# Three looped rounds written out with constant waits, and one broadcast copy split in two

## What was changed

The loop over the three rounds is now a loop of Python: each engine's program holds the round three times, and every wait and address in it is a constant. The steps and their order stay. The copy into `Qx` is made in two halves of eight heads, each with a signal of its own, and the first two `key` steps wait for one half each. The helper that counts VectorE's waits on itself is now made once for each round.

```diff
             for step in sections["pro"]:
                 do("pro", 0, step)
-            copy_of_b = eng.alloc_register()
-            with eng.Fori(0, B - 1) as b:
-                for n, step in enumerate(sections["body"]):
-                    if n % 8 == 0:
-
-                        eng.reg_mov(copy_of_b, b)
-                        batch = eng.snap(copy_of_b, min_val=0, max_val=B - 2)
-                    do("body", batch, step)
+            for b in range(B - 1):
+                for step in sections["body"]:
+                    do("body", b, step)
             for step in sections["epi"]:
                 do("epi", B - 1, step)
...
                 q = Qx[k % 2]
-                if n == 0:
-                    pe.wait_ge(ev("shiftT"), X + 1)
+                if n < 2:
+                    pe.wait_ge(ev("shiftT"), 2 * X + n + 1)
...
-                    dve.tensor_copy(Qx[k % 2][RS:P], nmT[RS:P].to_broadcast([P - RS, H, P])).then_inc(ev("shiftT"), 1)
+                    for n in range(2):
+                        dve.tensor_copy(Qx[k % 2][RS:P, 8 * n:8 * n + 8], nmT[RS:P].to_broadcast([P - RS, H // 2, P])).then_inc(ev("shiftT"), 1)
...
-                own = owns_[sec]
+                own = owns_.setdefault((sec, b), None)
                 if own is None:
-                    own = owns_[sec] = Own(dve, ev(f"d_{sec}"), b * N_OWN[sec] if sec == "body" else 0)
+                    own = owns_[sec, b] = Own(dve, ev(f"d_{sec}"), b * N_OWN[sec] if sec == "body" else 0)
```

More of the change, by code:

```diff
@@ L1278, in do @@
                     second_step(own, sec, b, kind, r, k)
-            owns_ = dict.fromkeys(("pro", "body", "epi"))
+            owns_ = {}
             dve.wait_ge(s_first, len(urgent) * 16)
@@ L1299, in _ @@
             go_through(dve, do)
-            assert owns_["body"].n == N_OWN["body"], owns_["body"].n
+            for b in range(B - 1):
+                assert owns_["body", b].n == N_OWN["body"], owns_["body", b].n
             own = Own(dve, ev("d_route"), 0)
```

## The program it belongs to

```python
x = x + cross_attention(layernorm(x), ctx_1024)    # 16 heads, 154 keys, softmax
y = layernorm(x)
h = rmsnorm(y, ln1_w)
q, k, v = h @ Wq + bq, h @ Wk + bk, h @ Wv + bv    # rope and rmsnorm on q and k
out = softmax(causal(q @ k.T / 4)) @ v             # 16 query heads, 4 key/value heads
y1 = y + (out * sigmoid(out @ Wg + bg)) @ Wo + bo
h2 = rmsnorm(y1, ln2_w)
e = argmax(h2 @ Wr + br)                           # one of 8 experts for each token
u = h2 @ W1[e] + b1[e]
y2 = y1 + (u[:512] * sigmoid(u[512:])) @ W2[e] + b2[e]
return x + y2
```

## The kernel as it stood

| what | value |
|---|---|
| measured, median of 3 runs | 1343.03 us (1336.64 to 1346.98) |
| profiled execution | 1340.17 us, span 1338.4 us |
| prologue, 0 to 186 us | PE busy 114.10, DVE 122.05, ACT 36.52 us |
| one round, 434 to 682 us | PE busy 198.31, DVE 171.13, ACT 122.82 us |
| epilogue, 931 to 1055 us | PE busy 111.02, DVE 43.84, ACT 84.36 us |
| routing and experts, 1055 to 1338 us | PE busy 243.79, DVE 120.52, ACT 67.13 us |
| granted TensorE clock, the same four | 0.77, 0.92, 0.95, 0.92 of full speed |

### Profiler output for the unedited kernel

The page is one execution under the profiler, slowest core; times in us unless marked ns, Lnnn a source line. Parts: engine busy times, 40 slices in busy tenths (PEclk is TensorE's granted clock), DMA queues, the critical chain, the costliest instruction groups (busy, mean ns, idle before and its releaser), DMA issues. The chain is left out here.

```text
span 1338.4 us, 25407 instructions
## 1 busy us (share of the span) xinstructions
PE 1070.2 (80%) x6994; PEld 597.0 (45%) x6995; DVE 790.7 (59%) x2093; ACT 557.0 (42%) x849; POOL 461.9 (35%) x626
## 2 busy tenths in 40 slices
PE   3756658888887698888668988875999749999996
PEld 2544533444445344444443544443233326666664
DVE  3687767467766756776756567766333354444442
ACT  0222225555543265656225565642677412222221
POOL 3144343143342423343333143533311113443442
PEclk8778778899987799999878899987999859999998
DMA  6112113123211233231213223224235362222221
GB/s 185 43 40 32 45 29 68 44 56 69 49 44 37 40 59 68 64 71 41 41 35 68 52 49 68 57 55 158 40 90 128 123 235 60 69 67 71 64 69 36
DMA packets 186724, 90.92 MB, mean 68 GB/s; under 512 B 157616, under 2 KB 179632, under 8 KB 186576
## 3 DMA queue, kind: packets, MB, share of 16 engines
q1 hardware_dynamic: 181616, 74.14, 23.1%
q0 software_dynamic: 4992, 15.34, 3.8%
HBM read 37.94 MB, written 13.76 MB: 39 GB/s over the span
## 5 line engine op out<-in xcount | busy, mean ns | idle before, releaser
L998 ACT ACTIVATE E<-ps_u 128x1024 f32<-128x1024 f32 (+1 forms) x384 | 369.3, 989 | 318.4 <-PE ps_u L845 176.2
L862 PE MATMUL ps_o<-E,Va 128*32 128x512 f32 x1152 | 187.8, 635 | 6.5 <-POOL E L647 6.5
L845 PE MATMUL ps_u<-W 97*128 97x512 bf16 x416 | 132.6, 408 | 15.6 <-ACT E L998 9.2
L939 PE MATMUL ps_u<-W,E 128*128 x312 | 142.3, 599 | 0.6 <-DVE E L1356 0.6
L723 PE MATMUL ps_m<-b 128*128 128x256 f32 (+1 forms) x384 | 127.1, 457 | 18.4 <-DVE mx L1158 11.3
L647 POOL TENSOR_SCALAR_AFFINE_SELECT E<-E 128x1024 f32<-128x1024 f32 x64 | 72.0, 1127 | 157.0 <-ACT E L998 157.0
L984 ACT ACTIVATE b<-ps_m 128x256 f32<-128x256 f32 (+1 forms) x128 | 54.0, 438 | 159.1 <-PE ps_m L718 104.9
L613 POOL TENSOR_TENSOR h_rs<-safe_h_rs,minus_half 128x20 f32<-128x20 f32 x32 | 117.8, 3683 | 2.7
L1158 DVE TENSOR_REDUCE mx<-ps_m 128x3 f32<-128x462 f32 x192 | 102.8, 578 | 27.0 <-PE ps_m L772 25.2
L718 PE MATMUL ps_m<-identf,b 128*128 128x128 f32 x320 | 58.3, 290 | 52.8 <-DVE b L1190 31.9
L723 PEld LDWEIGHTS ps_m<-b 128*128 128x128 f32 x384 | 72.0, 204 | 42.3 <-DVE mx L1158 13.5
(11 more groups left out here) (189 smaller groups left out, 1778.6 us busy)
## 6 DMA issues: line engine op xcount, KB each, us to landing
W<-in_L_ffn_W SPq DMA_DIRECT2D x8, 1024.0 KB, 8.4
W<-in_x SPq DMA_DIRECT2D x40, 128.0 KB, 2.3
b<-in_b SPq DMA_DIRECT2D x8, 640.0 KB, 4.2
token_rows<-base SPq DMA_DIRECT2D x32, 128.0 KB, 1.7
token_rows<-h SPq DMA_DIRECT2D x32, 128.0 KB, 1.7
W<-in_L_ffn_W SPq DMA_DIRECT2D x8, 512.0 KB, 8.5
b<-in_xw SPq DMA_DIRECT2D x4, 256.0 KB, 4.6
ctxT<-in_ctxT SPq DMA_DIRECT2D x5, 154.0 KB, 2.4
```

Of the source, the lines that this page charges most:

```text
L845: mm = pe.matmul(dst[:, (g % 2) * 512:(g % 2) * 512 + 512], keys, Qs[n % N_QS][0:RS + 1, HQ * g:HQ * g + HQ].rearrange("p h n -> p (h n)") ...
L862: mm = pe.matmul(ps_o[32 * g:32 * g + 32, :], Va[:, i, g], E[e][:, (g % 2) * 512:(g % 2) * 512 + 512], start=(r == FIRST[n]), stop=(r == l ...
L939: mm = pe.matmul(dst, xT[i][:, k * P:(k + 1) * P], w, start=False, stop=(k == 1), skip_group_check=True)
L998: act.activation(E[e][:, 0:width], ps_u[i][:, 0:width], ACT.Exp).then_inc(rd, 1)
```

## Measured

Run time went down by 3.1%.

The changed kernel takes 1298.2 us (median of 4 runs, 1294.62 to 1303.69), against 1339.84 us for the kernel before beside it: a ratio of 0.9686, 95% interval 0.9628 to 0.9745, or 41.6 us less.

What follows compares the result with a forecast made beforehand. It took the inner rounds, about 745 of 1338 us, as bound by in-order TensorE, 80% busy, waiting for VectorE and ScalarE. 7 + 3 + 4 = 14 us off 1343 gave 1329; it predicted 1328 us, range 1310 to 1342.

Steps and rivals of the forecast that it cites:

- the two jumps: Jumps back between the three inner rounds: VectorE and TensorE stand still together, 2 x 3.3 us, about 7 us gone.
- constant waits: Register arithmetic for waits in the inner rounds: mostly hidden, so removing it gives 3 us over three rounds.
- the split copy: 32x2048 copy in halves: TensorE starts 0.24 us earlier per tile, 8 us at most; VectorE spends 6 us more; counted 4.
- The clock: Granted clock falling as gaps close, together with engines short of instructions: would end at 1350 us; no separate size.
- The other side: Three times the round's code, fetched from memory, starves engines some 0.2 us at many places: 1350 us; over 1% slower 0.06.

## Review

### Why the prediction named the right parts and too small a sum

Forecast were 1328 us, from 7 us for the two jumps, 3 for constant waits and 4 for the split copy (the sum itself gives 1329); measured were 1298.2 us, 41.6 less than before. All three parts act and each was put too low.

**The main cause.** Writing the rounds out is what made the kernel faster: alone it took 1307.1 us against 1337.75 (ratio 0.9784, interval 0.9743 to 0.9825), some 30 of the 41.6 us. It has two halves of about 15 us. With the rounds written out but every wait and address worked out from a register again, the kernel took 1322.4 us; so by the medians 15.3 us left with the jumps back, and 15.3 us more with the register arithmetic.

**Constant waits, forecast 3 us, measured 15.3: the step that failed.** The forecast divided TensorE's idle time before the score matmuls, put down to "issue", by its count: 0.76 us in a round and 0.79 in the epilogue, which has constants already. It took the arithmetic for hidden and sized it from that one pair of rows of one engine. After the change the mean is 0.79 and 0.78 us, unmoved, while the time fell. What had differed was the count, 46 in a round against 35: with registers on TensorE the profile puts waits for ScalarE and VectorE down to "issue" too, and after the change they carry their own names. Most of the arithmetic is hidden indeed. On VectorE, though, 154 of 704 register operations of the kind `FUSED_REGOPS` in the rounds lie mostly outside its busy time, and 13.0 of the 58.1 us of this kind do; one of 131 ns, for an address, fills most of the 0.21 us between two steps that are now 0.04 us apart, while the addition for the wait between them ran hidden. At full clock one tile gained 0.57 us by constants. Over 24 tiles that is an estimate of 13.7 us, near the 15.3 measured. Waits and addresses changed together in every run, so how much each of the two brings is open.

**The jumps back, forecast 7 us.** The direct loss was about right: 5.3 us for two, from the same stretch with and without them. TensorE's sequencer shows the two taken branches with 3.52 us each, and the last one, not taken, with 0.08 us. The Trainium skill, page "Runtime: NRT & Kernel Launch", section "Instruction fetch mechanics", says that a taken branch whose target isn't in the instruction memory has to wait for a fetch from memory. By that rule the trace agrees on TensorE, and on VectorE and ScalarE, whose next instruction comes 2.5 to 3.0 us after the taken branch; on GpSimd and SyncE it comes after 0.3 us. But removing the jumps was worth 15.3 us (ratio 0.9898, interval 0.9859 to 0.9936), and the other 10 us weren't in the sum.

**The clock, forecast as a loss, came as a gain.** The forecast had the granted clock only as a danger: it might fall as the gaps close. It rose. With the same 6994 matmuls TensorE was busy 1070.2 us before and 1051.2 us after. The means of the runs were 0.882 to 0.894 before, 0.893 to 0.900 with the split alone, 0.897 to 0.902 without the jumps but with registers, 0.898 to 0.906 with the written-out rounds alone, 0.899 to 0.905 with both. A fall costs as much as a part of the change: one stretch of 382 matmuls took 54.54 us at 1.00 and 58.89 us at 0.91 in the same run of the kernel before. The page "TensorE: Matmul & The Clock Gate" of the Trainium skill, section "What's actually happening", has the gate in two states, 1.2 and 2.4 GHz; by that rule the trace agrees, as it stands at 0.50 for some 10 us and at 1.00 around it.

What the parts bring at full clock is 24 x 0.26 = 6 us for the split, 24 x 0.57 = 14 for constants and 5 for the jumps, an estimate of 25 in all, so 16 or so of 41.6 are left. The kernel before shows what the clock alone goes with, as its code never changed: its three runs at a mean clock of 0.882 to 0.884 took 1343.8 to 1348.0 us, its four at 0.892 to 0.894 1332.0 to 1335.5. That is 1.0 to 1.3 us for each 0.001 (an estimate: 1.3 by a straight line through its 18 runs, 1.0 by one slope fitted to the runs of all eight kernels, each about its own mean), and the mean over the runs rose from 0.889 to 0.9025 with the whole change: 14 to 18 us. Still no run holds the clock fixed while the code changes, so this share is argued, not shown by a run; and part of the gap between the two profiled executions, 2.5 us in the prologue, was luck of the clock. In the mean over the runs the split alone raised the clock from 0.889 to 0.896 and the loss of the jumps alone to 0.900; from there on the ranges overlap. Why it rises is not settled. The cleanest stretch with a fall lies in the first round, before a jump back was taken, after 6 us in which TensorE was busy 4.1.

**The split, forecast 4 us, measured 8.5.** A half was expected to take 0.45 us and takes 0.42; TensorE was expected to start 0.24 us earlier and starts 0.26 earlier. VectorE, counted as 59% busy, was so over the whole span; in the rounds it was busy 68%. Wrong was the deduction: the second half does not cost VectorE 0.2 us but 0.07, since it starts 0.35 us after the first, while that still runs. Alone the split took 1329.25 us against 1337.75 (ratio 0.9935). At full clock it gave 0.26 us a tile, the whole lead and nothing taken back; 24 tiles make 6 us, and the prologue's eight tiles gained nothing by it: with both parts the kernel led the one before by 2.3 us on the first of them, before the first split copy, and by 2.2 on the last.

**The other side, an engine short of instructions, did not come.** The instruction queues moved 1.14 MB after and 1.44 MB before, though the code holds the round three times; that fits a loop which fetches its round anew each time. All runs with the rounds written out were faster than the kernel before.

### What to carry to other kernels

Where five engines hand work to each other many times in a round, a loop whose counter goes into waits and addresses can pay for the arithmetic at many handovers, though most of it is hidden. Before calling it hidden, look on every sequencer for register instructions that lie outside the engine's busy time, and don't judge by the mean of idle time marked "issue" on one engine: its count can hold waits for others. For what a small change is worth, compare a stretch of the same matmuls at the same granted clock: there the kernels with and without the jumps agree to 0.01 us, and two windows of one kernel differed by at most 0.3 us, while a single fall of the clock costs 4. A change that closes gaps of TensorE can bring more than the gaps: here the clock rose with it.

### What the runs showed of the hardware

- Two copies of 32x1024 bf16 in a row on VectorE take 0.42 us each and 0.76 us together; one of 32x2048 takes 0.69 us.
- A taken jump back kept TensorE's sequencer for 3.52 us, while those of ScalarE, GpSimd and SyncE show 0.045 us and VectorE's 0.06 us for the branch; VectorE's next copy came 3.06 us late all the same. The next instruction of GpSimd's and SyncE's sequencers came after 0.3 us.
- On VectorE's sequencer an addition of 40 ns ran while the operation before it was still at work, and a register operation of 131 ns stood between two operations.
- Without the jumps but with all register work the kernel had 25387 instructions, against 25407 before, and was 1.0% faster.
